# Radix top-k search rounds on VectorE that compare a difference formed one round ahead, with work of the second attention layer moved to later stages

## What was changed

Before, a round formed (key - edge >= level) in one scalar_tensor_tensor of 16 x 15 elements, and kept the remainder in a second, small instruction. Now a table (key - level) of 16 x 16 elements is formed one round ahead, behind the compare and beside TensorE's count, and the round's compare is one tensor_scalar of the table against the edge. A sixteenth level that is always reached carries the running edge in the sum. In the fourth round two small instructions, which prepare the lower half of the key, stand ahead of the table.

The keys are made straight from the data, without a copied array first; the copy of the values is made in the last round. Behind the last round, the ties and the elements above are handled by one more count product on TensorE (far), and one VectorE instruction stands where there were four.

GpSimd's rotation of the second layer's keys waits for the aggregation behind the second search. TensorE's value product stays in the first search but is split over rounds 1 and 2; its bias on VectorE moves behind the first search, its spreading by chunks on TensorE into the second search, and VectorE's masking of these chunks behind the second search. The fillers of a round are 7 in the large searches and 4 in the small one, and 3 where other work stands in the round.

```diff
@@ -42,16 +42,19 @@
-IDLE = dict(start=20, keys=1, turned=3, tile=4, norm1=9, norm2=19, norm3=14, search=5, step=7, last=5, row=4)
+IDLE = dict(start=20, keys=1, turned=3, tile=4, norm1=9, norm2=19, norm3=14, search=5, step=7, busy=3, small=4, last=5, row=4)
...
 RADIX, DIGITS = 16, 4
-LV = RADIX - 1
+LV = RADIX
+ROUNDS = 2 * DIGITS
 HALF_KEY = float(RADIX ** DIGITS)
+ALWAYS = -float(2.0 ** 60)
+FAR = -8192.0
...
@@ -151,6 +154,7 @@
         prob = att(4 * (GK + 1)).rearrange("p (u n) -> p u n", u=4)
         pT = att(4 * NCH * P).rearrange("p (u c t) -> p u c t", u=4, c=NCH)
         attn = att(NT * D).rearrange("p (t d) -> p t d", t=NT)
+        ahead = [attn.rearrange("p t d -> p (t d)")[:, 16 * LV * j:16 * LV * j + 16 * LV] for j in range(2)]
         attnT = att(NT * DC * P).rearrange("p (t c q) -> p t c q", t=NT, c=DC)
         q_sb = att(2 * S).rearrange("p (g t) -> p g t", g=2)
         qa = att(2 * S).rearrange("p (g t) -> p g t", g=2)
@@ -341,6 +345,7 @@
             inv_std(1)
 
 
+            pool.wait_ge(agg_ps, 1)
             pool.wait_ge(k_raw, 4)
             turn = [att1[:, at:at + SK].unsqueeze(1).to_broadcast([P, 2, SK]) for at in (A_RA, A_RB)]
             pool.tensor_tensor(kraw, kraw, turn[0], ALU.mult).then_inc(k_step, 1)
@@ -441,7 +446,9 @@
             act.activation(pr_row, ps[:, ROW_BANK, 0:256], ACT.Gelu).then_inc(pr_copied, 1)
             act.preload_act_table_set("natural_log_exp_and_others")
             act.wait_ge(sm_dve, 3)
-            act.activation(expd[:, 0:8], raw[:, 0:8], ACT.Exp, bias=negmax, scale=1.0).then_inc(ew_done, 1)
+            act.activation(expd[:, 0:8].rearrange("p (g j) -> p g j", g=4),
+                           ps[:, COL_BANK, 0:256].rearrange("p (j g m) -> p g j m", g=4, m=32)[:, :, :, 0],
+                           ACT.Exp, bias=negmax, scale=1.0).then_inc(ew_done, 1)
             act.preload_act_table_set("gelu_and_others")
             act.wait_ge(agg_ps, 1)
             act.activation(agg_row, ps[:, AGG_BANK, 0:DV + 1], ACT.Copy).then_inc(agg_copied, 1)
@@ -534,12 +541,13 @@
                             ins = mm(out, wk[:, c, P * g:P * g + P], ctxT[:, c, 0:SK], c == 0, c == DC - 1)
                 ins.then_inc(k_ps, 1)
 
-            def values(layer):
+            def values(layer, halves=range(DC)):
                 _, two = weights(layer)
                 wv = two(A_WV)
-                for c in range(DC):
+                for c in halves:
                     ins = mm(ps[0:SK, VRAW_BANK[layer], 0:D], ctxT[:, c, :], wv[:, c, :], c == 0, c == DC - 1)
-                ins.then_inc(vraw_ps, 1)
+                if DC - 1 in halves:
+                    ins.then_inc(vraw_ps, 1)
 
             def chunk_values(layer, c5):
                 if c5 == V_ORDER[0]:
@@ -653,8 +661,8 @@
                     project(layer, t)
 
             def top_k(j, chunks, between={}):
-                step = (2 * DIGITS + 1) * j
-                for it in range(2 * DIGITS):
+                step = (ROUNDS + 1) * j
+                for it in range(ROUNDS):
                     pe.wait_ge(tk_cnt, step + it + 1)
                     wide = beside(chunks) * LV
                     for q in range(chunks * LV // wide):
@@ -663,13 +671,14 @@
                     ins.then_inc(tk_tot, 1)
                     if it in between:
                         between[it]()
-                    keep_clock(IDLE["step"] - 2 * (it in between), ROW_BANK)
-                pe.wait_ge(tk_cnt, step + 2 * DIGITS + 1)
+                    keep_clock(IDLE["busy"] if it in between else IDLE["step" if chunks == 16 else "small"], ROW_BANK)
+                pe.wait_ge(tk_cnt, step + ROUNDS + 1)
                 out = ps[:, COUNT_BANK, 0:chunks]
                 mm(out, ones_b, eqsum[:, 0:chunks], True, False)
                 mm(out, trim_b, eqb[:, 0:chunks], False, False)
-                pe.wait_ge(above_done, j + 1)
-                mm(out, ones_b, n_above.to_broadcast([P, chunks]), False, True).then_inc(tk_tot, 1)
+                pe.wait_ge(far_done, j + 1)
+                mm(out, ones_b, n_above.to_broadcast([P, chunks]), False, False)
+                mm(out, ident_b, far[:, 0:chunks], False, True).then_inc(tk_tot, 1)
                 keep_clock(IDLE["last"], ROW_BANK)
 
             pe.wait_ge(cleared, 1)
@@ -706,8 +715,7 @@
             pe.wait_ge(attn1_in, 16)
             pe.wait_ge(prepared, 2)
             keys(1)
-            chunks = {3 + n: (lambda c5=c5: chunk_values(1, c5)) for n, c5 in enumerate(V_ORDER)}
-            top_k(0, 16, {0: lambda: values(1), **chunks})
+            top_k(0, 16, {1: lambda: values(1, (0,)), 2: lambda: values(1, (1,))})
             pe.wait_ge(w_done, 1)
             pe.wait_ge(piw_in, 64)
             for c in range(16 - PR_DVE):
@@ -734,7 +742,8 @@
                 mm(ps[:, AGG_BANK, 128:129], onesf[0:1, :], nm[0:1, :]).then_inc(sm_pe, 1)
 
             keep_clock(IDLE["search"], ROW_BANK)
-            top_k(1, 8, {1: all_maxima, 2: spread_maximum})
+            chunks = {3 + n: (lambda c5=c5: chunk_values(1, c5)) for n, c5 in enumerate(V_ORDER)}
+            top_k(1, 8, {1: all_maxima, 2: spread_maximum, **chunks})
             pe.wait_ge(w_done, 2)
             pe.wait_ge(ffn_in, 48)
             for c in range(8):
@@ -1027,23 +1036,32 @@
                 ins.then_inc(tk_step, 1)
                 dve.wait_ge(tk_step, count[0])
 
-            def search(tot, halves, spare, low, n, k, meanwhile={}):
-
-
-                res = halves[:, :, 1]
-                for it in range(2 * DIGITS):
-                    scalar = 0.0 if it == 0 else nstep[it % 2]
-                    dve.scalar_tensor_tensor(out=reached[:, 0:LV * n].rearrange("p (c l) -> p c l", l=LV),
-                                             in0=res.unsqueeze(2).to_broadcast([P, n, LV]), scalar=scalar,
-                                             in1=digits[:, it % DIGITS, :].unsqueeze(1).to_broadcast([P, n, LV]),
-                                             op0=ALU.subtract, op1=ALU.is_ge).then_inc(tk_cnt, 1)
-                    if it > 0:
-                        link(dve.tensor_scalar(spare[it % 2], res, scalar, None, ALU.subtract))
-                        res = spare[it % 2]
+            def by_level(x, n):
+                return x.unsqueeze(2).to_broadcast([P, n, LV])
+
+            def by_element(row, n):
+                return row.unsqueeze(1).to_broadcast([P, n, LV])
+
+            def search(tot, halves, n, k, meanwhile={}):
+
+
+                hi, lo = halves[:, :, 1], halves[:, :, 0]
+                low, edge_of = rest_key[:, 0:n], above_edge[:, 0:n]
+                counted = reached[:, 0:LV * n]
+                table = [a[:, 0:LV * n].rearrange("p (c l) -> p c l", l=LV) for a in ahead]
+                for it in range(ROUNDS):
+                    edge = steps[:, it, LV - 1:LV]
+                    if it == 0:
+                        dve.tensor_tensor(counted.rearrange("p (c l) -> p c l", l=LV), by_level(hi, n),
+                                          by_element(digits[:, 0, :], n), ALU.is_ge).then_inc(tk_cnt, 1)
+                    else:
+                        dve.tensor_scalar(counted, ahead[it % 2][:, 0:LV * n], edge, None, ALU.is_ge).then_inc(tk_cnt, 1)
                     if it == DIGITS - 1:
-                        link(dve.scalar_tensor_tensor(out=low, in0=res, scalar=HALF_KEY, in1=halves[:, :, 0],
-                                                      op0=ALU.mult, op1=ALU.add))
-                        res = low
+                        link(dve.tensor_scalar(edge_of, hi, edge, HALF_KEY, ALU.subtract, ALU.mult))
+                        link(dve.tensor_tensor(low, edge_of, lo, ALU.add))
+                    if it + 1 < ROUNDS:
+                        link(dve.tensor_tensor(table[(it + 1) % 2], by_level(hi if it + 1 < DIGITS else low, n),
+                                               by_element(digits[:, (it + 1) % DIGITS, :], n), ALU.subtract))
                     if it in meanwhile:
                         meanwhile[it]()
                     dve.wait_ge(tk_tot, tot + it + 1)
@@ -1052,46 +1070,51 @@
                         total = cnt
                         link(dve.tensor_reduce(cnt, ps[:, COUNT_BANK, 0:m * LV].rearrange("p (c l) -> p l c", l=LV), AX,
                                                ALU.add))
-                    step = DIGITS if it == DIGITS - 1 else it % DIGITS
-                    link(dve.scalar_tensor_tensor(out=junk, in0=total, scalar=float(k), in1=steps[:, step, :],
-                                                  op0=ALU.is_ge, op1=ALU.mult, accum_out=nstep[(it + 1) % 2]))
-                return res, nstep[0]
+                    over = LV - 1 if it == DIGITS - 1 else LV
+                    link(dve.scalar_tensor_tensor(out=junk[:, 0:over], in0=total[:, 0:over], scalar=float(k),
+                                                  in1=steps[:, it, 0:over],
+                                                  op0=ALU.is_ge, op1=ALU.mult,
```

(105 more changed lines are left out.)

## What the kernel has to compute

```python
def _L0_ffn_ref(x, input_patterns, process_input_weights, process_values, output_input_weights, output_patterns):
    n_input, n_process, n_output, d_pv = (2048, 1024, 2048, 128)
    k_input, k_process, k_output = 256, 128, 256
    input_acts_seq = gelu(einsum('bsd,nd->bsn', x, input_patterns)).mean(axis=1)
    top_input_acts, top_input_idx = top_k(input_acts_seq, k_input)
    input_repr = zeros((B, n_input)).at[brow, top_input_idx].set(top_input_acts)
    process_acts = gelu(einsum('bn,pn->bp', input_repr, process_input_weights))
    top_process_acts, top_process_idx = top_k(process_acts, k_process)
    process_weights = softmax(top_process_acts)
    aggregated_value = einsum('bk,bkd->bd', process_weights, process_values[top_process_idx])
    output_acts_seq = gelu(einsum('bd,od->bo', aggregated_value, output_input_weights))
    top_output_acts, top_output_idx = top_k(output_acts_seq, k_output)
    out_per_seq = einsum('bk,bkm->bm', top_output_acts, output_patterns[top_output_idx])
    return broadcast_to(out_per_seq[:, None, :], (B, S, d_model))

x = x + tanh(g_xattn[0]) * xattn0(layernorm(x), ctx)
x = x + tanh(g_ffn[0])   * ffn0(layernorm(x))
x = x + tanh(g_xattn[1]) * xattn1(layernorm(x), ctx, mask)   # rotated queries and keys
x = x + tanh(g_ffn[1])   * moe(layernorm(x))                 # 16 experts, 32 tokens each
```

## The kernel as it stood

| | us |
|---|---|
| three runs | 177.94, 178.19, 192.71 |
| median | 178.19 |
| profiled execution, its own time | 178.07 |
| its span, slowest core (core 7) | 176.3 |
| spans of the eight cores | 169.5 to 176.3 |
| first search, from L1068 to the products after it | 47.07 to 61.12 |
| second search | 67.92 to 78.45 |
| third search begins / its last round's is_equal (L1075) | 83.03 / 94.88 |
| busy PE, DVE, ACT, POOL | 156.0, 81.2, 46.8, 24.1 |

### Profiler output for the unedited kernel

One profiled execution on the slowest core, in us unless ns is written; L12 is line 12 of the kernel. 1 busy time (PEld: TensorE's weight loads), 2 busy tenths in 40 slices (PEclk: granted clock), 3 DMA queues, 4 the chain that ended last, 5 costly groups with the idle time before them and its releaser, 6 DMA issues.

```text
span 176.3 us, 3231 instructions; the slowest of 8 cores (169.5 to 176.3 us)
## 1 busy us (share of the span) xinstructions
PE 156.0 (88%) x1315; PEld 107.9 (61%) x1315; DVE 81.2 (46%) x291; ACT 46.8 (27%) x109; POOL 24.1 (14%) x50
## 2 busy tenths in 40 slices
PE   7699997999977899999778879999999999939992
PEld 5475796888855555764445565887785723413651
DVE  0336935100297795752675459935495311110203
ACT  2333644244500003304000003740542222111110
POOL 4452002100070000000000160003435100000000
PEclk9999999999999999999999999999999999987999
DMA  4899999999999999999999299000799979984001
GB/s 110 232 319 327 313 346 327 327 344 349 332 314 346 307 340 337 349 326 358 335 331 340 101 326 335 12 0 0 251 277 310 312 291 285 312 278 193 4 0 60
DMA packets 7519, 45.64 MB, mean 259 GB/s; under 512 B 1104, under 2 KB 2896, under 8 KB 4688
## 3 DMA queue, kind: packets, MB, share of 16 engines
q1 hardware_dynamic: 7216, 45.17, 77.2%
q10 hardware_dynamic: 288, 0.27, 0.6%
HBM read 45.17 MB, written 0.26 MB: 258 GB/s over the span
## 4 chain that ended last, share of the span: by engine, by line
PE 62%; DVE 20%; DMA 9%; issue 3%; SPq 2%; POOL 1%; ACT 1%; DVEq 0%
PE ps L506 55%; DMA big<-in_ew 6%; DVE keep L1036 5%; DMA att<-in_ctx 3%; PE ps L597 3%; DVE keep L1053 2%; DVE keep L1056 2%; DVE keep L905 1%; PE ps L518 1%; SPq L288 1%; DVE keep L1159 1%; DVE keep L987 1%; DVE keep L1158 1%; POOL keep L315 1%; DVE keep L913 1%
## 5 line engine op out<-in xcount | busy, mean ns | idle before, releaser
L506 PE MATMUL ps<-keep 128*128 128x256 bf16 (+4 forms) x426 | 47.2, 252 | 8.1 <-DVE keep L1036 6.3
L506 PEld LDWEIGHTS ps<-keep 128*128 128x128 bf16 (+1 forms) x426 | 32.1, 104 | 22.0 <-DVE keep L1036 11.3
L506 PE MATMUL ps<-keep,first 128*128 128x256 f32 (+1 forms) x80 | 17.5, 381 | 0.0
L506 PEld LDWEIGHTS ps<-keep,first 128*128 128x128 f32 x80 | 14.9, 204 | 2.4 <-issue 0.4
L506 PE MATMUL ps<-att 64*128 64x308 f32 (+3 forms) x112 | 15.9, 329 | 0.0
L313 POOL TENSOR_TENSOR keep<-keep 128x1 f32<-128x1 f32 x8 | 1.7, 218 | 85.3 <-DVE keep L908 85.3
L506 PEld LDWEIGHTS ps<-att 128*128 128x128 f32 (+2 forms) x112 | 11.9, 189 | 1.6 <-issue 0.7
L506 PE MATMUL ps<-big,ffn 128*32 128x512 f32 x48 | 12.3, 631 | 0.0
L1187 DVE COPY swt<-ps 128x256 f32<-128x256 f32 x4 | 1.7, 425 | 21.0 <-PE ps L506 21.0
L1036 DVE SCALAR_TENSOR_TENSOR keep<-keep 128x240 bf16<-128x240 f32 (+3 forms) x24 | 10.7, 444 | 0.9
L506 PE MATMUL ps<-first,ffn 128*32 128x512 f32 x32 | 8.9, 708 | 0.0
(11 more groups left out here) (173 smaller groups left out, 251.4 us busy)
## 6 DMA issues: line engine op xcount, KB each, us to landing
big<-in_piw SPq DMA_DIRECT2D x4, 2048.0 KB, 34.9
big<-in_ew SPq DMA_DIRECT2D x5, 1536.0 KB, 24.3
att<-in_ew SPq DMA_DIRECT2D x3, 1536.0 KB, 13.6
first<-in_ew SPq DMA_DIRECT2D x2, 1536.0 KB, 25.6
ffn<-in_ew SPq DMA_DIRECT2D x2, 1536.0 KB, 10.6
first<-in_ew SPq DMA_DIRECT2D x6, 512.0 KB, 7.0
second<-in_attn SPq DMA_DIRECT2D x1, 2052.0 KB, 20.6
first<-in_pat SPq DMA_DIRECT2D x1, 2048.0 KB, 14.9
```

The costliest lines, as they stand in the source:

```text
L506: return pe.matmul(out, lhsT, rhs, start=start, stop=stop, skip_group_check=True)
```

## Measured

New time over old: 0.987, so faster.

The change makes the kernel faster by 1.3%: 175.57 and 175.86 us against 177.94, 178.14 and 178.19, ratio 0.987 with a 95% interval of 0.9845 to 0.9893. (Executions in which the cores of a whole die ran at a granted clock near 0.84, 187 to 193 us long with either kernel, are left out.) The profiled execution took 175.86 us; its slowest core, core 6, has a span of 174.0 us, and the eight spans reach from 167.4 to 174.0. The slowest cores of the two profiles begin their first search at the same time (47.07 and 47.08 us), and from the first update behind the third search they need 76.9 us before and 77.1 after to the end; so nearly all of their difference lies in between.

A forecast was written before the change was run, and what follows sets the result against it. The prediction took a serial VectorE-TensorE loop to bound the searches. Savings of 1.9 us in the first, 0.5 in the second and 0.8 in the third, less 0.1 for GpSimd, made 3.1 us: 175.1 us, range 173.5 to 177.0.

The forecast's parts named there:

- The searches are a serial loop, and time saved there reaches the end: Three searches: bound by a VectorE-TensorE loop; the later 10.5 us weight wait follows compute's progress, so savings reach the end.
- Moving GpSimd's rotation and the bias out of the first search: First search, two rounds of 1.96 and 1.89 us against 1.39 undisturbed: moving that work away removes 1.06 us, once.
- The 0.1 us that GpSimd was to cost in its new place: Behind the second search: GpSimd's 3 us there give about 0.1 us back, as VectorE has few, small instructions.
- The leading copy at 0.20 us in each search: Start of each search: the leading copy goes, saving 0.20 us.
- The compare at 0.35 us and the table at 0.42 us, hidden: Seven rounds: compare 0.48 to 0.35 us, table hidden under the count; 0.85 us saved per large search, about 0.4 in the small.
- The fourth round gives back: Fourth round of each search: two small instructions precede its table, giving back 0.4, 0.4 and 0.3 us.
- the tail: Behind each search's last round: the last addition goes but the far product comes, saving about 0.17 us per search.
- The second search: Small search: 0.5 us saved in sum; the values' spreading and fewer fillers fit in its 1.09 us rounds on TensorE.
- the first search (0.2): First search: copy 0.20, rounds 0.85, moved work 1.06 and tail 0.17, less fourth round 0.40, save 1.9 us.
- The third search: Third search, a large one: 0.8 us saved in sum, its tail included.
- The way to the other side: Late or 0.5 us table ends rounds; with fourth rounds, TensorE-bound second search and falling clock, about 178.9 us, slower than before.

## Looking back

### Why the prediction was right, and which terms were missed

The prediction was 175.1 us with a range of 173.5 to 177.0, and the kernel took 175.7. The main cause of the measured gain is that the three searches and what follows them became 2.46 us shorter, on every core alike (52.29 to 49.83 us from the first search to the update behind the third). About half of that, 1.27 us, is the moved work with its fillers: it appears when the moves alone are made to the old kernel. The other 1.19 us come with the search's new form: 0.64 from the copy that no longer leads each search, 0.76 from the rounds, and 0.21 lost again behind the searches. Of the 0.76 the compare and the table explain some 0.6; the rest is the one long round of the old third search (1.54 us with the moves alone, 1.30 after, where its neighbours fell from 1.40), whose cause is not known.

**The searches are a serial loop, and time saved there reaches the end.** Right. The expert weights' wait was 10.5 us before and 11.3 after, on other cores, but the loads are issued by the compute, and the queue still stood idle ahead of them (DMA share 0.01 from 110 to 120 us). The stage sum fell by 2.46 us and the kernel's time by 2.4.

**Moving GpSimd's rotation and the bias out of the first search was priced at 1.06 us.** Right: 1.03 measured with the moves alone. The rotation put back into the changed kernel cost 0.81 us, the compare then taking up to 0.73 us instead of 0.35. The 0.1 us that GpSimd was to cost in its new place did not appear: the stretch behind the second search took 5.85 us with and without it.

**The leading copy at 0.20 us in each search.** Right: from a search's first instruction to its first compare it took 0.63 us before and 0.42 after in the large searches, 0.61 and 0.40 in the small one.

**The compare at 0.35 us and the table at 0.42 us, hidden.** Right: 0.354 and 0.420. In the kernel before, a tensor_scalar of 1024 columns took 0.754 us and a scalar_tensor_tensor of as many 1.285. Between 256 and 1024 columns the tensor_scalar costs 0.52 ns a column, and between 128 and 256 the table's tensor_tensor costs 1.05 (0.286 and 0.420 us). The Trainium skill (VectorE: DVE Perf Modes, "Mode 2×_2P — use both read ports for one tensor") gives the reason: a tensor_scalar of float32 in SBUF can read through both ports and give two results a cycle, which an instruction with a second tensor can't; the rows agree. A round fell from 1.40 to 1.30 or 1.29 us, 0.10 to 0.11 instead of the forecast 0.12. With the table formed behind the count instead, a round took 1.68 us: its place decides.

**The fourth round gives back.** Right in size: 1.40 to 1.68 us, where 0.4 more on the forecast round of 1.28 was expected.

**Missed: the first round.** It grew from 1.27 to 1.37 us, where no change was assumed. 0.08 of it lies between the start of the count on TensorE and the reduction (0.33 us before, 0.41 after). Before, VectorE had nothing to do in that gap; now it has the table. With the table formed behind the count, VectorE again goes on 0.34 us after the count's start, so it is not the count's sixteenth level. In the small search the same gap is 0.47 us with a table behind the compare and 0.40 in the last round, which has none. So an instruction of its own that VectorE must wait out there costs some 0.07 us even when it ended early. In most old rounds a small instruction stood there already, so only the first round pays anew in a large search, and about 0.1 us per large search was overlooked.

**Missed: the tail.** The prediction took 0.17 us off each search for the removed addition. VectorE did have its weights 0.17 us earlier (1.26 to 1.09 us from the is_equal), but the next products started 0.06 us later (1.32 to 1.38). TensorE still worked off five filler products of 0.107 us each. Before, these ended just as VectorE was done; with one more product ahead of them they outlast it. With two fillers fewer the three stretches shortened by 0.62 us in sum, which shows this cost. This is the largest term of the miss: 0.51 us forecast as saved, 0.21 lost, so 0.72 us in all, more than the 0.6 by which the sum of 3.1 us was too high.

**The second search: right by luck in its parts.** Forecast 0.5 us with its tail, of which 0.3 in the search itself. Measured 0.59 in the search and 0.08 back behind it. But 0.22 of it came with the moves and their fillers alone, not from the new form. With the old filler counts in the changed kernel the search is 0.14 us longer. The 0.3 us more than forecast here and the 0.1 that GpSimd did not cost covered part of what the tails (0.72) and the first search (0.2) fell short. The third search, 0.60 us against 0.65 without its tail, also came near only with the old kernel's long round in it.

**The way to the other side was partly real.** It said that a table which starts late or takes 0.5 us would end the rounds, and that with this and a clock that falls with fewer fillers the gain would be lost. The table took 0.42 us and was hidden in all rounds but the fourth. The falls are real. In the small search TensorE was busy 8.67 of 9.20 us before and 7.75 of 8.70 after. In the two profiles of the changed kernel 2 of 16 cores fell from 73.2 us on, to 0.58 of the clock on the mean of 72 to 80 us, and lost 2.0 us there, nearly the whole gain on such a core. The Trainium skill (TensorE: Matmul & The Clock Gate, "HAM oscillation — how this bites in real kernels") tells of a clock gate that puts the array back to half its clock when it stands idle between products. The rows agree in the level of the falls, 1.2 GHz, but show no standstill ahead of them: TensorE was busy 5.15 of the first 6.00 us of that search on a core that fell and 5.17 on one that did not, against 5.67 with 7 and 5 fillers. With 7 and 5 fillers in the small search no core fell. How often this sets the time stays open: in three of the four profiled executions with single falling cores such a core was the slowest (175.6 us with the moves alone, 173.0 with three fillers in the tail, 176.7 with the rotation put back), in the changed kernel's own it was not (173.7 of 174.8), and the kernels' times in later sessions vary by more than the effect.

### What to carry to other kernels

In a loop that two engines pass back and forth, form ahead of the wait what doesn't depend on the answer, and check it against the gap: a table of 0.42 us in a gap of 0.45 was hidden, and with two small instructions ahead of it it was not. Price the plain removals too: of what the new form gave here, the dropped copy made 0.64 us and all 24 rounds together 0.76. After any change of a stage's tail count again the filler products behind it, since here a saving of VectorE was worth nothing while they still ran; and after taking fillers away look at the granted clock of every core, in more than one execution. Keep GpSimd's elementwise work away from VectorE's critical instructions: here it cost them 0.81 us.

### What the runs showed of the hardware

The search's stages repeat to within 0.03 us over all cores, while the cores' whole spans differ by 6.6 us; a change of 0.2 us can be read from stages that no ratio of whole times resolves. A VectorE instruction that only has to be waited out ahead of a wait for TensorE cost 0.07 us though it had ended before (0.33 to 0.41 us, 0.40 to 0.47 us). And a fall of the TensorE clock met single cores and not others in one and the same execution, seven of eight times 6.1 to 6.4 us behind the start of the second search (the kernel with the table behind the count left out), though TensorE had been as busy on a core that did not fall (5.17 of 6.00 us) as on those that did (5.15 and 5.16).
